# Slot table of the expert stage built on chip by one-hot matmuls, and transposes of two heads of P next to each other

**Profiler page.** The page is one execution under the profiler, slowest core; times in us unless marked ns, Lnnn a source line. Parts: engine busy times, 40 slices in busy tenths (PEclk is TensorE's granted clock), DMA queues, the critical chain, the costliest instruction groups (busy, mean ns, idle before and its releaser), DMA issues. The chain is left out here.

```text
span 914.5 us, 13047 instructions
## 1 busy us (share of the span) xinstructions
PE 858.2 (94%) x4405; PEld 727.5 (80%) x4405; DVE 614.6 (67%) x1220; ACT 472.5 (52%) x841; POOL 366.9 (40%) x436
## 2 busy tenths in 40 slices
PE   4899999799999999999999988899999799999998
PEld 3678886588888888888888876688889688999875
DVE  5888754476767767666677764533266388999965
ACT  2543224366566666666666764221132387888840
POOL 2658762344444353535353220000107535555323
PEclk9999999999999999999999999899999989999999
DMA  7134456221312112121300027544130624222336
GB/s 267 47 143 162 157 180 175 54 76 41 95 42 78 58 55 81 54 73 55 81 22 21 25 83 244 139 128 161 41 117 2 233 79 167 72 91 71 109 105 195
DMA packets 69985, 93.19 MB, mean 102 GB/s; under 512 B 30832, under 2 KB 45856, under 8 KB 67744
## 3 DMA queue, kind: packets, MB, share of 16 engines
q1 hardware_dynamic: 59488, 72.34, 25.1%
q0 software_dynamic: 9424, 18.18, 6.7%
q10 hardware_dynamic: 1008, 1.84, 0.5%
HBM read 102.58 MB, written 27.62 MB: 142 GB/s over the span
## 5 line engine op out<-in xcount | busy, mean ns | idle before, releaser
L741 POOL TENSOR_SCALAR probs<-probs,row_inv 112x487 f32<-112x487 f32 x128 | 86.9, 692 | 170.2 <-DVE row_inv L871 170.2
L807 ACT ACTIVATE probs<-bank,neg_bias,rq 112x487 f32<-112x487 f32 x128 | 97.1, 759 | 41.6 <-DVE neg_bias L887 39.5
L784 ACT ACTIVATE p_t_hi<-bank 125x448 fp32r<-125x448 f32 x128 | 69.8, 545 | 50.7 <-PE bank L962 50.7
L861 DVE TENSOR_TENSOR p_t_lo<-bank,p_t_hi 125x448 fp32r<-125x448 f32 x128 | 79.4, 620 | 17.7 <-ACT p_t_hi L784 15.1
L878 DVE CUSTOM_DVE_ANT_0 bank<-bank,mask 112x487 f32<-112x487 f32 x128 | 84.9, 664 | 4.3 <-PE bank L184 4.3
L962 PEld LDWEIGHTS bank<-ident,probs 112*125 112x125 f32 x512 | 75.6, 188 | 5.9
L182 PE MATMUL bank<-wctx_hi,ctx_t_hi 128*125 128x512 f32 x192 | 79.1, 412 | 1.0 <-DVE k_tok L829 0.7
L184 PE MATMUL bank<-wctx_hi,ctx_t_lo 128*125 128x512 f32 x192 | 75.6, 394 | 0.0
L183 PE MATMUL bank<-wctx_lo,ctx_t_hi 128*125 128x512 f32 x192 | 75.6, 394 | 0.0
L962 PE MATMUL bank<-ident,probs 112*125 112x112 f32 x512 | 75.2, 269 | 0.0
L182 PE MATMUL bank<-w_hi,xt_hi 128*128 128x512 f32 x168 | 68.4, 407 | 7.2 <-DVE w_lo L426 6.6
(11 more groups left out here) (226 smaller groups left out, 2299.9 us busy)
## 6 DMA issues: line engine op xcount, KB each, us to landing
wraw<-in_wqkv SPq DMA_DIRECT2D x8, 1024.0 KB, 5.3
q_roped<-q_out SPq DMA_DIRECT2D x28, 256.0 KB, 2.0
q_tok<-q_roped SPq DMA_DIRECT2D x8, 896.0 KB, 5.6
attn_t<-o_t SPq DMA_DIRECT2D x32, 224.0 KB, 2.4
ctx_raw<-in_ctxt SPq DMA_DIRECT2D x8, 750.0 KB, 4.7
expert_rows<-wo_raw SPq DMA_DIRECT2D x21, 256.0 KB, 2.0
expert_raw<-attn_t SPq DMA_DIRECT2D x3, 1024.0 KB, 6.2
up_raw<-in_sw SPq DMA_DIRECT2D x5, 512.0 KB, 5.2
```

What stands on the lines that cost most here:

```text
L741: nc.gpsimd.tensor_scalar(p[:, 0:NKEY], p[:, 0:NKEY], ri[:, col:col + 1], 1.0, ALU.mult, ALU.mult).then_inc(normed, 1)
L784: nc.scalar.activation(pT[g % 2][0][:, :, h * L:(h + 1) * L], pbank[h % 2][0:CR, 0:NKT * L].rearrange("r (t l) -> r t l", t=NKT), ACT.Copy ...
L807: nc.scalar.activation(Pm[(g % 2) * REP + h][:, 0:NKEY], sbank[h % 2][0:L, 0:NKEY], ACT.Exp, bias=nb[:, col:col + 1], scale=c["rq"][:, bas ...
L861: nc.vector.tensor_tensor(pT[g % 2][1][:, :, h * L:(h + 1) * L], pbank[h % 2][0:CR, 0:NKT * L].rearrange("r (t l) -> r t l", t=NKT), f32(p ...
```

**Starting point.**

| what | us |
|---|---|
| time, median of 3 runs | 916.65 |
| the profiled execution's own time | 916.25 |
| its span in the profile | 914.5 |
| TensorE busy (matmul) | 858.2 (94%) |
| VectorE busy | 614.6 (67%) |
| ScalarE busy | 472.5 (52%) |
| GpSimd busy | 366.9 (40%) |
| dense part of the last stage, first matmul | at 663.96 |
| VectorE's routing of the slots (first slots to slot numbers) | 682.19 to 688.5 |
| scatters to the table, first issue to last | 687.89 to 706.97 |
| reload of the table landed | 715.64 |
| load of the second tile's up weights, issued and landed | 722.21, 729.5 |
| first matmul of the second expert tile | 733.84 |
| the two fp32 matmuls that count pairs (56 columns each), between two fp32r ones | 675.30 to 675.86 |
| TensorE busy between 200 and 500 us, where attention runs | 296.8 of 300 |

**Reference program.**

```python
# attention: x is 8 x 112 x 512, the context 8 x 375 x 512, 16 heads, 4 key/value heads
probs = jax.nn.softmax(scores, axis=-1)              # 112 x 487 for each batch and head
out = jnp.einsum('bhlm,bmhd->blhd', probs, v_full)
x = x + tanh(g_xattn) * (out @ wo)
# feed-forward: X = layernorm(x) as 896 x 512, 8 experts of 352, top 2
scores = sigmoid(X @ gate_w.T)
idx = top_k(scores + router_bias, 2); w = scores[idx] / sum(scores[idx])
y = (silu(X @ W1[e]) * (X @ W3[e])) @ W2[e]          # for each expert e
out = sum over the two picked e of w * y
out = out + (silu(X @ sw1.T) * (X @ sw3.T)) @ sw2.T  # shared expert
x = x + tanh(g_ffn) * out
```

**Patch.** In attention, the transposes of P for heads 0 and 2 move ahead of the scores matmuls of the step, so that they stand right behind those of the heads 3 and 1 of the step before. In the last stage the 14 scatters, the DRAM table, its clearing and its reload go. In their place VectorE fills, for each of 14 groups of 128 pairs, a 128 x 128 one-hot matrix of places (`mark_places`) and a 128 x 42 matrix of token numbers and weights by tile (`fill_table`); TensorE adds up 14 fp32 matmuls of the two in PSUM, behind the first half of column tile 3, and VectorE reads the table there. The loads of the rows of tiles 0 and 1 both stand ahead of the down weights of tile 0.

```diff
@@ -981,18 +982,18 @@
                             pe.wait_ge(ktlo, b * NKT + NKT)
                             pe.wait_ge(vlo, b * NCT + NCT)
                             pe.wait_ge(vslo, b + 1)
+                    if h % 2 == 0 and exists(*back(b, g, 1)):
+                        p_t(*back(b, g, 1), h)
                     if not (is_first(b) and g == 0 and h < 2):
                         pe.wait_ge(exped, n - 1)
                     cols = slice(h * L, (h + 1) * L)
                     bank = sbank[h % 2]
                     mm3(nc, bank[0:L, 0:NSC], qT[g % 2][0][:, cols], qT[g % 2][1][:, cols],
                         kT[par][0][:, g, :], kT[par][1][:, g, :], True, True).then_inc(scored, 1)
-                    if h == 0 and exists(*back(b, g, 1)):
-                        p_t(*back(b, g, 1), h)
                     if exists(*back(b, g, 2)):
                         vb, vg = back(b, g, 2)
                         pv_part(vb, par if g >= 2 else 1 - par, vg, h)
-                    if h and exists(*back(b, g, 1)):
+                    if h % 2 and exists(*back(b, g, 1)):
                         p_t(*back(b, g, 1), h)
                     if h == 1 and g < NKV - 1:
                         q_t(b, par, k, g + 1)
@@ -1035,8 +1036,7 @@
 
 def gather_rows(nc, dst, src, routed, i):
 
-    t = block_at(i)
-    return nc.gpsimd.indirect_dma_start(dst, None, src, bass.IndirectOffsetOnAxis(ap=routed["xidx"][:, t:t + 1], axis=0))
+    return nc.gpsimd.indirect_dma_start(dst, None, src, bass.IndirectOffsetOnAxis(ap=routed["xidx"][:, i:i + 1], axis=0))
 
 
 def load_up(sp, io, up, j):
@@ -1371,14 +1374,9 @@
             @block.sync
             def _(sp):
                 load_down(sp, io, draw, down_raw_in)
-                sp.wait_ge(cleared, 1)
-                sp.dma_start(scratch["slots"].rearrange("(p t) c -> p (t c)", p=128), zeros[:]).then_inc(emptied, 16)
                 for j in range(RING, NJ):
                     sp.wait_ge(uplo, j + 1 - RING)
                     load_up(sp, io, up, j)
-                for i in range(TOPK):
-                    sp.wait_ge(scattered[i], 16 * NTT)
-                sp.dma_start(table[:], scratch["slots"].rearrange("(p t) c -> p t c", p=128)).then_inc(table_in, 16)
                 for i in range(NBLK):
                     sp.wait_ge(y_read, i + 1)
                     sp.dma_start(scratch["y"].rearrange("(p t) d -> t p d", p=128)[block_at(i)], ys[i % 2]).then_inc(y_out[i % 2], 16)
@@ -1390,17 +1388,10 @@
 
             @block.gpsimd
             def _(pool):
-                nc.gpsimd.memset(zeros[:], 0.0).then_inc(cleared, 1)
                 nc.gpsimd.memset(cum[:, 0, :], 0.0).then_inc(cleared, 1)
                 nc.gpsimd.memset(ones[:], 1.0).then_inc(cleared, 1)
-                pool.wait_ge(cleared, 3)
+                pool.wait_ge(cleared, 2)
                 nc.gpsimd.memset(hidden[TAIL:, NFT, :], 0.0).then_inc(cleared, 1)
-
-                def scatter(i):
-                    pool.wait_ge(placed, i + 1)
-                    for t in range(NTT):
-                        nc.gpsimd.indirect_dma_start(scratch["slots"], bass.IndirectOffsetOnAxis(ap=slot[:, i, t:t + 1], axis=0),
-                                                     pay[:, i, t, :], None).then_inc(scattered[i], 16)
 
                 def load_expert_up(i):
@@ -1417,18 +1408,15 @@
                         pool.wait_ge(xt, i - NXG + 1)
                     gather_rows(nc, xg[i % NXG][:], scratch["x2"], index, i).then_inc(x_in[i % NXG], 16)
 
-                pool.wait_ge(cleared, 4)
-                pool.wait_ge(emptied, 16)
-                scatter(0)
-                scatter(1)
+                pool.wait_ge(cleared, 3)
                 pool.wait_ge(wset, 1)
                 load_expert_up(0)
                 for i in range(2):
                     pool.wait_ge(routed["x2_out"][i], 16 * ((NTT + 1 - i) // 2))
                 pool.wait_ge(xset, 1)
                 load_rows(0)
+                load_rows(1)
                 load_expert_down(0)
-                load_rows(1)
                 pool.wait_ge(dlo, 1)
                 load_expert_up(1)
                 pool.wait_ge(h_done, 2 * NJ)
@@ -1622,16 +1610,39 @@
                     then(V.tensor_tensor(sl[:], cum[:], xb[:, 0:NTT * E].rearrange("l (b e) -> l b e", b=NTT), ALU.add))
                     then(V.tensor_scalar(tile[:], sl[:], 1 / SLOTS, (0.5 - SLOTS / 2) / SLOTS, ALU.mult, ALU.add))
                     then(V.tensor_scalar(tile[:], tile[:], ROUND, ROUND, ALU.add, ALU.subtract))
-                    then(V.tensor_scalar(sl[:], sl[:], float(NBLK), None, ALU.mult))
-                    then(V.scalar_tensor_tensor(out=sl[:], in0=tile[:], scalar=float(1 - SLOTS * NBLK), in1=sl[:], op0=ALU.mult, op1=ALU.add))
+                    then(V.scalar_tensor_tensor(out=place[:], in0=tile[:], scalar=float(-SLOTS), in1=sl[:], op0=ALU.mult, op1=ALU.add))
                     for i, one in enumerate((one1, two1)):
-                        then(V.tensor_tensor(pk[:], one[:], sl[:], ALU.mult))
-                        then(V.tensor_reduce(pos[:, i, :], pk[:], AX.X, ALU.add))
-                        then(V.tensor_tensor(eq[:], one[:], gf[:], ALU.mult))
-                        then(V.tensor_reduce(pay[:, i, :, 1], eq[:], AX.X, ALU.add))
-                        then(V.tensor_copy(pay[:, i, :, 0], routed["token"][:]))
-                        then(V.tensor_copy(slot[:, i, :], pos[:, i, :]))
-                        dve.sem_inc(placed, 1)
+                        for src, dst in ((tile, at_tile), (place, at_place), (gf, pair_w)):
+                            then(V.tensor_tensor(pk[:], one[:], src[:], ALU.mult))
+                            then(V.tensor_reduce(dst[:, i, :], pk[:], AX.X, ALU.add))
+
+                def fill_table():
+
+                    def over_tiles(ap):
+                        return ap.unsqueeze(2).broadcast_to([128, TOPK * NTT, NBLK])
+
+                    def pairs(a):
+                        return a[:].rearrange("l i t -> l (i t)")
+
+                    token, weight = fills[:, :, 0, :], fills[:, :, 1, :]
+                    then(V.tensor_tensor(weight, routed["blk"][:].unsqueeze(1).broadcast_to([128, TOPK * NTT, NBLK]), over_tiles(pairs(at_tile)), ALU.is_equal))
+                    for i in range(TOPK):
+                        here = slice(i * NTT, (i + 1) * NTT)
+                        then(V.tensor_tensor(token[:, here, :], weight[:, here, :], routed["token"][:].unsqueeze(2).broadcast_to([128, NTT, NBLK]), ALU.mult))
+                    then(V.tensor_tensor(weight, weight, over_tiles(pairs(pair_w)), ALU.mult))
+
+                def mark_places():
+                    for n in range(TOPK * NTT):
+                        V.tensor_scalar(places[:, n, :], routed["iota"][:], at_place[:, n // NTT, n % NTT:n % NTT + 1], None, ALU.is_equal).then_inc(filled, 1)
+
+                def pair_rows():
+                    then(V.scalar_tensor_tensor(out=row_f[:], in0=at_place[:], scalar=float(NBLK), in1=at_tile[:], op0=ALU.mult, op1=ALU.add))
+                    then(V.tensor_copy(slot[:], row_f[:]))
+
+                def read_table():
+                    dve.wait_ge(tabled, 1)
+                    V.tensor_copy(xidx[:], xb[:, TABLE:TABLE + NBLK]).then_inc(xset, 1)
+                    then(V.tensor_copy(slot_w[:], xb[:, TABLE + NBLK:TABLE + 2 * NBLK]))
 
                 def place_experts():
@@ -1694,6 +1705,8 @@
                 place_pairs()
                 gated(1, 1)
                 split(3)
+                fill_table()
+                mark_places()
                 place_experts()
                 for i in range(2):
                     dve.wait_ge(routed["x2_out"][i], 16 * ((NTT + 1 - i) // 2))
@@ -1702,11 +1715,11 @@
                 split(4)
                 down_rest_shared()
                 gated(3, 0)
+                read_table()
+                pair_rows()
                 gated(3, 1)
                 split(5)
                 gated(4, 0)
-                dve.wait_ge(table_in, 16)
-                V.tensor_copy(xidx[:], table[:, :, 0]).then_inc(xset, 1)
                 gated(4, 1)
                 up_rest(0, 0)
                 gated(5, 0)
@@ -1727,7 +1740,7 @@
                         dve.wait_ge(ut, i)
                     else:
                         dve.wait_ge(padded, 1)
-                    V.scalar_tensor_tensor(out=u[:, 0:INTER], in0=h3b[i % 2][:, 0:INTER], scalar=table[:, block_at(i), 1:2],
+                    V.scalar_tensor_tensor(out=u[:, 0:INTER], in0=h3b[i % 2][:, 0:INTER], scalar=slot_w[:, i:i + 1],
                                            in1=esil[:], op0=ALU.mult, op1=ALU.mult).then_inc(hid_set, 1)
                     if i + 1 < NBLK:
                         x_lo(i + 1)
+                    pe.wait_ge(cleared, 3)
                     chosen = both[:].rearrange("l b e -> l (b e)")
                     nc.tensor.matmul(xb[:, 0:NTT * E], routed["before"][:], chosen, start=True, stop=True)
```

(32 more changed lines are left out.)

**Outcome.** Run time stayed within half a per cent, down by 0.26%.

| | before | after |
|---|---|---|
| time, median of 20 runs each, us | 916.82 | 914.49 |
| ratio, 95% interval | | 0.9974 (0.9963 to 0.9984) |
| the profiled execution's own time / span | 916.25 / 914.5 | 915.0 / 913.2 |

A forecast was written before the change was run, and what follows sets the result against it. TensorE was taken to bound both places; about minus 2 us in the last stage and minus 2.5 in attention made minus 4.5, giving 912.2 us, expected within 906.5 to 917.0.

The forecast's parts named there:

- The waits of 9.1 us ahead of the first two expert tiles go: Last stage: TensorE's waits of 2.6 and 6.5 us should go; with most of the slow stretch, minus 11.5 us.
- VectorE's new operations, 4.3 us, make TensorE wait 2.5 us for the gated product: Last stage: four fills and 14 one-hot operations ahead of the product, about 4.3 us, give TensorE a new 2.5 us wait.
- The 14 table matmuls cost 3.4 us: Last stage, TensorE: the 14 fp32 matmuls cost about 3.4 us, priced from 0.56 for the two count matmuls.
- Waits of 1.3 and 1.4 us come up that the long ones covered: Last stage, TensorE: waits for split rows appear, 1.3 us for tile 0 and 1.4 us for tile 1.
- The slow stretch behind the long wait goes: Last stage: 11 us at granted clock 0.77, costing TensorE about 2.4 us more, should mostly go.
- The allowance of 1 us for a slow stretch behind the new wait: Last stage: the new wait for the gated product may draw its own slow stretch, 1 us.
- The last stage gains 2 us: Sum of all last-stage gains and costs: about minus 2 us.
- Attention gains 2.5 us, by 43 changes between transposes and fp32r matmuls that go at 0.05 to 0.08 each: Attention, TensorE: about 43 changes between fp32 transposes and fp32r matmuls go at 0.05 to 0.08 us each, minus 2.5 us.
- Slower, if two transposes in a row hold up the scores: Attention: scores feeding VectorE come 0.2 us late at each of 64 pairs, about 923 us; slower had chance 0.13.

**Why the prediction held and which step of it failed.**

The prediction was 912.2 us, 4.5 us faster, in a range of 906.5 to 917.0; measured were 914.49 us and 2.4 us faster, inside the range but about half the forecast gain. The main cause of the small gain is that the slot table built on chip pays almost everything back: for 9.1 us of waits and a slow stretch that go, it brings a new wait of 2.4 us, 3.1 us of matmuls, and 3.0 us of waits that the long ones had covered. The table alone gave 915.27 us against 916.99 (ratio 0.9987, 0.9974 to 0.9999), and the reordered transposes alone 913.28 us (0.9964, 0.9949 to 0.9979). Step by step:

- *The waits of 9.1 us ahead of the first two expert tiles go.* They did: 2.6 us for rows and 6.5 us for the second tile's weights are gone from the trace. That the longer one came from late issue was shown by moving only that one weight load ahead of the wait for token indices, in the kernel with its scatters: 909.22 us, ratio 0.9924, the 6.5 us down to 1.4.
- *VectorE's new operations, 4.3 us, make TensorE wait 2.5 us for the gated product.* The operations took 4.4 us (690.92 to 695.36) and the wait was 2.4 us. With the product put ahead of them, and of eleven small ones (2.8 us) that stood in front of it before the change too, the wait vanished and the changed kernel took 909.80 us in place of 914.49.
- *The 14 table matmuls cost 3.4 us.* They took about 3.1 us, 28 entries from 703.98 to 707.03 by the chain of waits.
- *Waits of 1.3 and 1.4 us come up that the long ones covered.* They were 1.54 and 1.42 us. With these, the second tile started at 734.49 us after and 733.84 us before: up to there nothing is won.
- *The slow stretch behind the long wait goes.* It did: from 734 to 745 us the granted clock was 0.77, part of the time at 1.2 GHz, behind the idle time, and is 1.00 (2.4 GHz) after. The allowance of 1 us for a slow stretch behind the new wait came out uneven: between 690 and 700 us the granted clock was 1.00 in the changed kernel and 0.87 with the table alone. The table alone needed 59.7 us from the matmul that counts the pairs to the second tile, the changed kernel 58.1.
- *The last stage gains 2 us.* The table alone gave 1.2 us by its ratio, in an interval from 0.1 to 2.4.
- *Attention gains 2.5 us, by 43 changes between transposes and fp32r matmuls that go at 0.05 to 0.08 each.* This is the step that failed. The size was right by luck, 376.5 to 373.8 us, but neither the price nor the place was. By the starts of the matmuls a change to transposes and back costs about 0.01 us: the forecast counted that the first fp32r matmul behind transposes holds its successor for 0.28 us in place of 0.20, and not that it starts 0.04 us behind the last transpose in place of 0.11. What was gained is a wait that the forecast didn't name. Ten times TensorE's scores waited for the low part of Q transposed, which VectorE makes right behind its split of P of head 2, and each such wait made them start 0.42 us late, 4.2 us in all. With the transposes of head 2 alone moved, attention fell to 373.5 us and those starts were 1.5 us late in all. With those of head 0 alone moved, where 23 of the 40 changes that the whole reordering saves are saved, attention stayed at 376.4 us: the wait for Q now holds up the moved transposes.
- *Slower, if two transposes in a row hold up the scores.* It didn't happen: TensorE was busy for 298.3 of 300 us between 200 and 500 us, 296.8 before. The 923 us given for this case is also mis-added: 64 times 0.2 us on top of 912.2 makes 925.

The parts add to 0.9951 (0.9964 and 0.9987) and the whole is 0.9974, 2.1 us less gain. The intervals nearly cover that, and the two stages show their full gains in the changed kernel's trace, 2.7 us in attention and 2.2 from pair count to end. What that execution lost was elsewhere: 2.1 us in a load of attention output (8.3 us to land, 6.2 to 6.5 in seven other traces, one of a kernel with the same code up to there), 1.1 at the start of the dense part, and 0.8 ahead of attention. The last two aren't tied to the change: between 662 and 672 us the granted clock was 0.66, where the kernel with the same code up to there had 0.85 and all others 0.83, and the start of attention lies anywhere from 170.6 to 174.3 us in eight traces whose code is the same up to it. The changed kernel with the product put first came to 0.9930, which is about what the parts less 2.4 us of wait give (0.9925). Whether the load is late in most runs of the changed kernel stays open, as one execution of it was traced.

Behind the attention step stands the order of work on ScalarE: it stood idle for 1.10 us until P's high part could start at 409.21, and took Q's at 409.65 us, though Q's transposes had been issued at 404.13. The trace agrees here with the Trainium skill, page "TensorE: Matmul & The Clock Gate", section "Architectural detail: the array is 16× 32×32, not 1× 128×128", which says that the queues of ScalarE and VectorE are strictly first in, first out.

**What to carry to other kernels.**

When a long wait ends with a load, look first at what stands ahead of that load in its queue and doesn't feed it: here one moved weight load was worth 7 us, while 14 scatters replaced by 18 vector operations and 14 matmuls, which reached the same wait by another way, were worth 1.2. Work added to an engine off the critical path needs a place in its program order: the same operations cost TensorE 2.4 us in front of a product that it needed and no wait of its own behind it. If a reordering helps, move its halves one at a time before you believe in the cause: one half held all the gain here, and it was by what stood behind the moved work in two other engines' queues. And price a matmul, a change of kind or a wait from start to start over the whole sequence: one distance of 0.28 us in place of 0.20 looked like a cost that the distance before it had already paid back.

**What the runs showed of the hardware.**

- Most indirect scatters of 128 rows of 8 bytes went out on GpSimd every 1.26 us (0.96 and 0.30 of issue), with single ones of 1.90 and 2.43 us, so that 14 took from 687.89 to 708.24 us (the 706.97 us given with the profile before is the end of the thirteenth). The weight loads behind them, which needed nothing of them, waited all that time.
- GpSimd's own entry tells nothing of a load's length: the second tile's weights landed 7.3 us after their issue in the kernel before (722.21 to 729.5), and its entry there is 1.01 us long. The trace agrees with the Trainium skill, "Perfetto Trace Analysis", section "DMA Instruction — SWDGE (GPSIMD)", which says that the reported end is that of writing the descriptors.
- An idle time of 2.4 us of TensorE was followed by full clock in one kernel (1.00 between 690 and 710 us) and by a slower stretch in another (0.87 and 0.96), with the same code in this stage. Idle times of 1.5 and 1.4 us ahead of the first two expert tiles were followed by 1.00 (728 to 739 us) in the changed kernel and by 0.84 with the gated product first. Behind the 6.5 us wait of the kernel before and the 6.3 us wait with the attention order alone the granted clock was 0.77 and 0.76 over 11 us, a mix of the levels 1.2 and 2.4 GHz.
- A 128 x 128 one-hot matrix by one compare against a column of numbers took VectorE 0.2 us (14 in 2.84 us), and an fp32 matmul of 128 x 128 by 42 columns 0.22 us of TensorE (14 in 3.05 us).
- Plain fp32 transposes and fp32r matmuls can alternate almost for free: four transposes took 0.44 us between fp32r matmuls and 0.43 us ahead of further transposes. An idle time that the profile shows ahead of a matmul is less than what the matmul is late by: 0.19 us shown, 0.42 us by the starts, as a matmul's entry includes its pipeline.
